# One of sixteen softmax halves normalised on VectorE in place of GpSimd

## The diff under test

Step 1's half, and no other, is normalised on VectorE, by one instruction over all eight heads placed right behind the reciprocal. GpSimd leaves step 1 out. As two engines now produce `pn`, the semaphore `norm_done` becomes two, one for each of the two buffers, and the four places that wait for it count halves of their own buffer.

```diff
+DVE_NORM = (1,)
...
-        total_done = sem("total_done"); inv_done = sem("inv_done"); norm_done = sem("norm_done")
+        total_done = sem("total_done"); inv_done = sem("inv_done")
+        norm_done = [sem(f"norm_done{r}") for r in range(2)]
...
-                sp.wait_ge(norm_done, n + 1)
+                sp.wait_ge(norm_done[r], unit(it, t) + 1)
...
-                    wait(act, norm_done, n - 1)
+                    wait(act, norm_done[r], unit(it, t))
...
-                wait(dve, norm_done, n - 1)
+                wait(dve, norm_done[r], unit(it, t))
                 dve.reciprocal(inv_total[:, r, :], total[:, r, :]).then_inc(inv_done, 1)
+
+            def normalise(it, t):
+
+                n, r, att = it.duo(t), t % 2, t // 8
+                dve.wait_ge(inv_done, n + 1)
+
+                wait(dve, pt_in[r], unit(it, t) * 16)
+                dve.sem_inc(dve_waited, 1)
+                low = pn[:, r, :].bitcast(U8).rearrange("p (h k b) -> p h k b", k=P, b=2)
+                dve.scalar_tensor_tensor(out=low[:, :, :, 0], in0=heads(ex[:, r, :]),
+                                         scalar=inv_delta[:, 4 * att + 3:4 * att + 4],
+                                         in1=inv_total[:, r, :].unsqueeze(2).to_broadcast([P, 8, P]),
+                                         op0=ALU.mult, op1=ALU.mult).then_inc(norm_done[r], 1)
...
                         sum_inverse(b1, t1)
+                        if t1 in DVE_NORM:
+                            normalise(b1, t1)
...
-                last.then_inc(norm_done, 1)
+                last.then_inc(norm_done[r], 1)
...
-                    if b1.has_duo(t1):
+                    if b1.has_duo(t1) and t1 not in DVE_NORM:
                         normalise(b1, t1)
```

## What the kernel has to compute

```python
def _fq(x, delta, zp, n_bits):
    xi = _round_ste(x / delta) + zp
    xq = jnp.clip(xi, 0.0, 2.0 ** n_bits - 1.0)
    return (xq - zp) * delta

def _attn(x, ctx, wq, wk, wv, wo, bo, dq, dk, dv, dw):
    # q, k, v: 16 heads of 16 features
    ...
    sim = jnp.einsum('bhid,bhjd->bhij', _fq(q, dq, 128.0, 8), _fq(k, dk, 128.0, 8)) * SCALE
    attn = jax.nn.softmax(sim, axis=-1)
    out = jnp.einsum('bhij,bhjd->bhid', _fq(attn, dw, 0.0, 8), _fq(v, dv, 128.0, 8))
    out = out.transpose(0, 2, 1, 3).reshape(b, n, D)
    return out @ wo + bo

h1 = _ln(x, ln1_g, ln1_b)
x = _attn(h1, h1, a1_wq, ...) + x
h2 = _ln(x, ln2_g, ln2_b)
x = _attn(h2, context, a2_wq, ...) + x
h3 = _ln(x, ln3_g, ln3_b)
hg = h3 @ ff_w1 + ff_b1
a, g = jnp.split(hg, 2, axis=-1)
x = a * jax.nn.gelu(g, approximate=False) @ ff_w2 + ff_b2 + x
```

## The kernel as it stood

| what | value |
|---|---|
| time, median of 3 (range) | 2846.15 us (2845.43 to 2846.72) |
| the profiled execution | 2839.08 us, span 2837.3 us |
| PE (TensorE) busy | 2592.5 us, 91% |
| DVE (VectorE) busy | 2203.8 us, 78% |
| ACT (ScalarE) busy | 2200.9 us, 78% |
| POOL (GpSimd) busy | 2263.9 us, 80% |
| `pn`, line 1001, GpSimd | 4096 instructions, 1872.8 us, mean 475 ns |
| longest chain of waits, by engine | POOL 30%, PE 25%, ACT 17%, issue 15%, DVE 9% |

### One profiled run, no edit

One profiled execution on the slowest core, in us unless ns is written; L12 is line 12 of the kernel. 1 busy time (PEld: TensorE's weight loads), 2 busy tenths in 40 slices (PEclk: granted clock), 3 DMA queues, 4 the chain that ended last, 5 costly groups with the idle time before them and its releaser, 6 DMA issues.

```text
span 2837.3 us, 65784 instructions
## 1 busy us (share of the span) xinstructions
PE 2592.5 (91%) x16476; PEld 1941.1 (68%) x16476; DVE 2203.8 (78%) x4384; ACT 2200.9 (78%) x8062; POOL 2263.9 (80%) x4582
## 2 busy tenths in 40 slices
PE   5669999999999999999999999999999999999888
PEld 4447767777776776776767777767777677767666
DVE  4787778888777888787878887888878788878752
ACT  3578888888888888888888888888888888788751
POOL 2698888988888888888898888888888889888841
PEclk8679999999999999999999999999999999999999
DMA  4243333333333333333333333333333333333311
GB/s 113 56 82 72 72 81 72 75 75 82 68 81 74 74 75 84 77 71 82 72 75 75 80 70 81 73 75 75 85 76 71 81 72 76 75 79 70 68 38 27
DMA packets 617875, 209.88 MB, mean 74 GB/s; under 512 B 548304, under 2 KB 617296, under 8 KB 617296
## 3 DMA queue, kind: packets, MB, share of 16 engines
q1 hardware_dynamic: 612272, 206.65, 34.1%
q10 hardware_dynamic: 5280, 0.41, 0.2%
HBM read 55.99 MB, written 16.78 MB: 26 GB/s over the span
## 4 chain that ended last, share of the span: by engine, by line
POOL 30%; PE 25%; ACT 17%; issue 15%; DVE 9%; DMA 2%; DVEq 0%; POOLq 0%; ACTq 0%; SPq 0%
POOL pn L1001 27%; PE L L453 17%; ACT ex L619 11%; PE L L474 3%; POOL rstd L1015 2%; DVE total L808 2%; PE L L445 2%; ACT hq_hi L634 2%; DMA pt<-pn 2%; DVE bn L917 2%; DVE hq_lo L846 2%; ACT L619 1%; PE O L550 1%; ACT gelu L647 1%; PE S L534 1%
## 5 line engine op out<-in xcount | busy, mean ns | idle before, releaser
L1001 POOL TENSOR_SCALAR pn<-ex,inv_total,inv_delta 128x128 uint8<-128x128 f32 x4096 | 1872.8, 475 | 418.8 <-DVE inv_total L816 399.9
L619 ACT ACTIVATE ex<-S,shift 128x128 f32<-128x128 f32 x4096 | 1301.9, 383 | 333.5 <-POOL pn L1001 303.3
L784 DVE TENSOR_REDUCE negmax<-S 128x8 f32<-128x1024 f32 x512 | 621.2, 1213 | 217.5 <-PE S L534 217.3
L619 ACT ACTIVATION_READ_ACCUMULATOR ex<-S,shift 128x1 f32 x2432 | 556.7, 229 | 44.4 <-issue 44.4
L474 PE MATMUL L<-w,y 128*128 128x256 f32 x2048 | 483.9, 391 | 3.4 <-DVE xb L891 1.7
L453 PE MATMUL L<-hf_hi,w_hi 128*128 128x512 f32 x1024 | 440.3, 430 | 11.8 <-ACT gelu L647 10.7
L474 PEld LDWEIGHTS L<-w,y 128*128 128x128 f32 x2048 | 395.0, 198 | 62.4 <-DVE x L880 5.6
L453 PE MATMUL L<-hf_lo,w_hi 128*128 128x512 f32 x1024 | 405.8, 396 | 0.0
L453 PE MATMUL L<-hf_hi,w_lo 128*128 128x512 f32 x1024 | 405.1, 396 | 0.0
L808 DVE TENSOR_REDUCE total<-ex 128x4 f32<-128x512 f32 (+1 forms) x352 | 272.8, 775 | 83.7 <-ACT ex L619 81.3
L550 PE MATMUL O<-pt,vp 128*32 128x128 f16 x4096 | 214.0, 225 | 97.9 <-DMA pt<-pn 93.9
(11 more groups left out here) (106 smaller groups left out, 4240.8 us busy)
## 6 DMA issues: line engine op xcount, KB each, us to landing
xin<-in_x SPq DMA_DIRECT2D x32, 512.0 KB, 3.8
xr<-in_x SPq DMA_DIRECT2D x32, 512.0 KB, 3.7
xin<-in_ctx SPq DMA_DIRECT2D x32, 512.0 KB, 3.7
out<-xb SPq DMA_DIRECT2D x64, 256.0 KB, 2.2
pt<-pn SPq DMA_TRANSPOSE x512, 3.0
y<-in_ff_w SPq DMA_DIRECT2D x2, 1024.0 KB, 5.9
w<-in_ff_w SPq DMA_DIRECT2D x1, 1024.0 KB, 10.1
ex<-in_a_wq SPq DMA_DIRECT2D x1, 256.0 KB, 3.8
```

What stands on the lines that cost most here:

```text
L619: last = act.activation(ex[:, r, h * P:(h + 1) * P], S[:, 2 * r + q, (h % 4) * P:(h % 4 + 1) * P], ACT.Exp, bias=shift[:, r, h:h + 1], sca ...
L784: dve.tensor_reduce(negmax[:, r, :], heads(S[:, 2 * r:2 * r + 2, :].rearrange("p a n -> p (a n)")), AX.X, ALU.max, negate=True).then_inc(m ...
L1001: last = pool.tensor_scalar(low[:, h, :, 0], ex[:, r, h * P:(h + 1) * P], inv_total[:, r, h:h + 1], inv_delta[:, 4 * att + 3:4 * att + 4], ...
```

## Measured

New time over old: 1.0055, so slower.

| what | before | after |
|---|---|---|
| time, median (range) | 2846.43 us (2845.43 to 2849.91) | 2864.52 us (2852.54 to 2867.32) |
| after / before | | 1.0055, 95% interval 1.0032 to 1.0078 |
| profiled execution, its span | 2839.08, 2837.3 us | 2852.54, 2850.4 us |
| PE busy | 2592.5 us | 2605.9 us |
| DVE busy | 2203.8 us | 2226.3 us |

The change made the kernel slower by about 0.55% (the medians alone give 1.0064, inside the interval). The profiled execution of the changed kernel, 2852.54 us, is the fastest of its four; the other three took 2863 to 2867 us. GpSimd is busy 106 us less, VectorE only 22 us more, and TensorE, whose instructions are the same, is busy 13.4 us longer, which is what the profiled execution lost (2852.54 - 2839.08 = 13.5 us).

What follows compares the result with a forecast made beforehand. TensorE is busy 91% of the span, but GpSimd was taken to set the pace at the head of each group's cycle. 32 groups x 0.35 us = +11 us gave 2857 us, 8 times in 10 between 2836 and 2870.

Steps and rivals of the forecast that it cites:

- VectorE's pass delays step 2's reciprocal by about 0.4 us, and GpSimd's run by 0.35 us: Head of each group's cycle: the added VectorE pass delays GpSimd and step 4's exponentials, 32 groups x 0.35 us = +11 us.
- The pass itself: VectorE behind step 1's reciprocal: one added pass over 1024 elements, estimated at 1.35 us with the wait on the reciprocal.
- VectorE's idle time up to the value cast: VectorE before step 2's reciprocal: 0.25 + 0.72 = 0.97 us idle, leaving that reciprocal about 0.4 us later.
- Step 2 cannot start earlier on GpSimd: Taking step 1's 4.01 us off GpSimd gains no earlier start: step 2's reciprocal ends at 1376.22, against a start at 1376.59.
- Little of TensorE's 2.09 us wait for step 1's transposed half counts: TensorE's 2.09 us wait goes, but little counts: the scores behind it need step 3's exponentials, which waited only 0.17 us for GpSimd.
- The strongest way to the other side: Pass fits VectorE's idle time, TensorE's head start carries through: 32 x 0.6 = 19 us, to 2827 us; faster by over 0.2%: 0.22.
- The head start: TensorE, in the case for a faster kernel: about 0.6 us per group carries through, 19 us in all.

## Afterwards

### Why the prediction came near in time and was wrong in cause

The main cause: the change closed an idle gap of TensorE, and with that moved the places where TensorE's granted clock falls from 1.00 to 0.50 of full speed. Before, TensorE idled 2.1 us ahead of the products of step 1, and in 14 of 26 cycles the clock fell behind that gap, at 13 to 17 us into the cycle, where a later gap took up what was lost: cycles with that fall and without it both average 83.84 us. With step 1's half ready earlier, the early gap shrank to 1.05 us and the clock held there. In 12 of 26 cycles it fell instead behind the next gap of 1.6 us, at 30 to 34 us, amid the products that feed the gelu and stand ahead of the next scores. Each of those cycles lasts 1.06 us more (84.96 against 83.90 us): 12 x 1.06 = 12.7 of the 13.5 us that the profiled execution lost.

Three runs show it. With the change kept whole and only the transpose of step 1's half held back, the ratio to the kernel before was 1.0007. With the change kept and three useless products in the later gap, it was 0.9999, with more work on TensorE. The kernel before, with four useless products in its early gap and nothing else changed, went to 1.0079. Two fillers that overran their gaps decide nothing by their times: six products in the later gap of the changed kernel ended its falls, but the ratio was 1.0083, and eight in the early gap of the kernel before ended its falls at 1.0001.

Point by point:

- **The time.** 2857 us was forecast, 2864.52 us measured, the ratio 1.0055 against 2857 / 2846.15 = 1.0038. That it came near is luck: the delay it was added up from was nearly absent, and a loss that was not in the sum took its place.
- **VectorE's pass delays step 2's reciprocal by about 0.4 us, and GpSimd's run by 0.35 us.** This term failed. On average over the cycles the reciprocal moved by 0.16 us and GpSimd's start by 0.11 us, and cycles without a late fall grew only from 83.84 to 83.90 us, 32 x 0.06 = 2 us in place of 11. The pass itself was under-estimated, 1.54 us with its wait against 1.35 us. But VectorE's idle time up to the value cast took up 0.97 us of it, as forecast, and the two value casts to bf16 took 0.49 us against 0.68 us, which had not been reckoned with. What made them shorter no run shows: GpSimd was idle beside them here, but in the kernel before with four useless products in TensorE's early gap they took 0.51 us on average (0.49 to 0.52) with GpSimd busy.
- **Step 2 cannot start earlier on GpSimd.** Right: with step 1 off its hands, GpSimd idled 3.14 us until VectorE's reciprocal for step 2.
- **Little of TensorE's 2.09 us wait for step 1's transposed half counts, as the scores behind it wait for the exponentials of step 3.** The reason is right: 1.05 us of the gap was left ahead of those scores. But shortening the gap was put down as a small gain at most, and this step failed: it moved the falls of the clock, which cost 12 x 1.06 = 12.7 us.
- **The strongest way to the other side, the pass absorbed and TensorE's head start worth 0.6 us a group.** The pass was nearly all absorbed. The head start, 0.68 us for the scores behind the early gap, bought nothing: it went into the next gap, which before stood open only in cycles without an early fall and now stands open in all that were looked at.

A gap alone does not bring a fall. In the trace of the changed kernel the clock fell behind a gap of 1.60 us that ended at 1485.32, and the four output products from 1485.98 on took 1.83 us in place of 1.13. But the scores and the products of a half right behind the gap still ran at a granted clock of 1.00, the fall came 1.0 us after its end, and in 14 of the 26 cycles none followed the same gap.

What stays open: before, the cycles without an early fall had a late gap of about 1.64 us too, and no fall followed. Why the clock falls in some cycles and not in others was not settled. The unprofiled times after the change, 2863 to 2867 us, lie further from those before, 2845 to 2850 us, than the profiled one from its own (2852.54 against 2839.08). Their mean granted clock is on record as 0.966 to 0.967, against 0.969 in the profiled one, which would fit more falls; how many, and where in the cycle, no trace shows.

### What to carry to other kernels

When a change closes a wait of TensorE off the critical path, look up where its granted clock falls and which slack pays for the fall. Here, with the early gap down from 2.1 to 1.05 us, the falls moved from 13 to 17 us into the cycle, where they cost nothing, to 30 to 34 us, where each cost 1.06 us. Compare the cycles of the loop one by one before trusting a mean: here a loss of 0.5% was no uniform delay but about half of the cycles longer by 1.1 us. A few useless products in a gap show whether the clock is what a gap costs, but take their size from the trace, as a filler that was too long cost more here than the falls (ratio 1.0083 with six products, 1.0055 without).

### What the runs showed that was not expected

- GpSimd's power function in the second layer norm, 128 x 4 elements, took 1.85 us beside VectorE's pass, in each of the 26 cycles, and 1.04 us without it, in the kernel before. The pass ran until 1376.27 + 1.29 = 1377.56, and the power function, from 1376.60 on, took 0.81 us longer, a little less than the 0.96 us of the overlap. But the GpSimd instruction ahead of it, which began at 1376.29, 0.02 us after the pass, took 0.23 us as it did before. Why the one grew and the other did not, no run shows. The longer power function cost nothing here, as ScalarE began its layer norm at 1379.60, after the offset that waits for it was written at 1378.53 + 0.20.
- The early falls of the kernel before were free: its cycles with such a fall and without it both average 83.84 us.
- One 128 x 128 by 128 x 256 product in f32 took 0.45 to 0.52 us at full clock (eight took 3.62 us, six 2.86, three 1.56) and left two records in the trace, so a count of records is no count of products.
